# Empty expert tiles at every third place of the order instead of at its end

## The edit

The order of tiles gets its spare places at 3, 6, 9, ..., 21. A table says which places are filled: with n empty tiles in all, the first n of the spare places are empty, and each filled place has its rank among the filled ones. POOL works it out (five small operations) from the count of tiles while DVE goes on; DVE waits for it ahead of the cast of tokens. At an empty place PE skips the up product, the transposes of the hidden rows and, in the next place, the down product. The transposes of the next tile's x are no longer skipped, and ACT and DVE take the next x also at an empty place. The last place is always filled. When a place is filled, PE no longer waits for the count of the last such product ahead of the branch.

```diff
+            pool.iota(iota_tc[:], [[1, TC]], base=1, channel_multiplier=0, **exact).then_inc(route_consts, 1)
+            pool.iota(thirds[:], [[1, TC // 3], [0, 3]], base=0, channel_multiplier=0, **exact).then_inc(route_consts, 1)
+            pool.memset(tile_filled[:, 0:1], 1.0).then_inc(route_consts, 1)
...
+            table = Steps(pool, table_step)
+            pool.wait_ge(route_consts, 8)
+            pool.wait_ge(tiles_counted, 1)
+            table.then(pool.tensor_scalar(spare_tiles[:], tiles_end[:, E - 1:], -1.0, float(SLOT_TILES + 1), ALU.mult, ALU.add))
+            table.then(pool.tensor_scalar(spares_to[:], thirds[:], spare_tiles[:, 0:1], None, ALU.min))
+            table.then(pool.tensor_tensor(out=tile_rank[:], in0=iota_tc[:], in1=spares_to[:], op=ALU.subtract))
+            table.then(pool.tensor_tensor(out=tile_filled[:, 1:], in0=tile_rank[:, 1:], in1=tile_rank[:, :-1], op=ALU.subtract))
+            pool.tensor_tensor(out=tile_slot[:], in0=tile_rank[:], in1=tile_filled[:], op=ALU.mult).then_inc(tiles_placed, 1)
...
 # ACT, an empty place
                 def pass_tile():
-                    if not last:
-                        act.wait_ge(xg_turned, t + 2)
-                        pass_on(act, xT_hi_ready, t + 1)
-                    give_y(t - 1, 1 - r)
+                    take_x(t + 1, 1 - r)
+                    if not first:
+                        give_y(t - 1, 1 - r)
...
 # DVE, routing
-            own.then(dve.tensor_tensor_scan(tiles_end[:], ones8[:], tiles_of[:], 0.0, ALU.mult, ALU.add))
+            dve.tensor_tensor_scan(tiles_end[:], ones8[:], tiles_of[:], 1.0, ALU.mult, ALU.add).then_inc(tiles_counted, 1)
+            dve.wait_ge(tiles_counted, 1)
...
+            dve.wait_ge(tiles_placed, 1)
             own.step(dve.tensor_tensor(cast_token[:, :, 0, :], slot_hi[:].unsqueeze(2).to_broadcast([P, 2 * NT, TC]),
-                                       iota_tc[:].unsqueeze(1).to_broadcast([P, 2 * NT, TC]), ALU.is_equal))
+                                       tile_slot[:].unsqueeze(1).to_broadcast([P, 2 * NT, TC]), ALU.is_equal))
...
-            own.then(dve.tensor_scalar(tile_used[:], tile_e[0:1, :], float(E), None, ALU.is_lt))
+            own.then(dve.tensor_copy(tile_used[:], tile_filled[0:1, :]))
...
 # DVE, an empty place
-                    if not last:
-                        dve.wait_ge(xT_hi_ready, t + 2)
-                        pass_on(dve, xT_lo_ready, t + 1)
-                    take_y(t - 1, 1 - r, first)
+                    take_x(t + 1)
+                    if not begin:
+                        take_y(t - 1, 1 - r, first)
...
 # PE
             def when_used(used, done, n, products, skipped):
-                pe.wait_ge(done, n)
                 pe.nop(nofuse=True)
                 with pe.If(used == 1):
                     products()
                 with pe.Else():
+                    pe.wait_ge(done, n)
+                    pe.nop(nofuse=True)
                     for count in skipped:
                         pe.sem_inc(count, 1)
...
-            def tile(t, r, first=False, last=False, spare=False):
+            def tile(t, r, first=False, last=False, spare=False, spare_before=False):
                 used = is_used(t) if spare else None
                 up(t, used=used)
                 if not last:
-                    turn_x(t + 1, 1 - r, used=used)
-                down(t - 1, first, spare)
+                    turn_x(t + 1, 1 - r)
+                down(t - 1, first, spare_before)
                 turn_hidden(t, used=used)
...
-            with pe.Fori(1, FULL_TILES // 2 - 1) as j:
-                for r in (1, 0):
-                    tile(2 * j + 2 - r, r)
-
-            with pe.Fori(FULL_TILES // 2 - 1, (SLOT_TILES - 3) // 2) as j:
-                for r in (1, 0):
-                    tile(2 * j + 2 - r, r, spare=True)
+            with pe.Fori(0, (SLOT_TILES - 5) // 6) as j:
+                for i in range(3, 9):
+                    tile(6 * j + i, i % 2, spare=i % 3 == 0, spare_before=i % 3 == 1 and i > 3)
             tile(SLOT_TILES - 2, 1, spare=True)
```

More of the change, by code:

```diff
@@ L56 @@
 SLOT_TILES = 2 * T // P + E - 1
-FULL_TILES = 2 * T // P
 TC = SLOT_TILES + 1
@@ L222, in perceiver_layer @@
         tiles_end = route("tiles_end", [P, E])
+        spare_tiles = route("spare_tiles", [P, 1])
+        spares_to = route("spares_to", [P, TC])
+        tile_rank = route("tile_rank", [P, TC])
+        tile_filled = route("tile_filled", [P, TC])
+        tile_slot = route("tile_slot", [P, TC])
+        thirds = route("thirds", [P, TC])
         slot_base = route("slot_base", [P, E])
@@ L328, in perceiver_layer @@
         placed = sem("placed")
+        tiles_counted, table_step, tiles_placed = sem("tiles_counted"), sem("table_step"), sem("tiles_placed")
         block = ctx.enter_context(nc.Block())
@@ L522, in _ @@
             pool.iota(iota128[:], [[1, P]], base=0, channel_multiplier=0, **exact).then_inc(route_consts, 1)
-            pool.iota(iota_tc[:], [[1, TC]], base=0, channel_multiplier=0, **exact).then_inc(route_consts, 1)
+            pool.iota(iota_tc[:], [[1, TC]], base=1, channel_multiplier=0, **exact).then_inc(route_consts, 1)
+            pool.iota(thirds[:], [[1, TC // 3], [0, 3]], base=0, channel_multiplier=0, **exact).then_inc(route_consts, 1)
+            pool.memset(tile_filled[:, 0:1], 1.0).then_inc(route_consts, 1)
             pool.wait_ge(route_consts, 1)
             pool.iota(down8[:], [[-1, E]], base=E, channel_multiplier=0, **exact).then_inc(route_consts, 1)
+            table = Steps(pool, table_step)
[6 more added lines that the diff above has]
+            pool.tensor_tensor(out=tile_slot[:], in0=tile_rank[:], in1=tile_filled[:], op=ALU.mult).then_inc(tiles_placed, 1)
             def gather(t, r, first=False):
@@ L817, in _ @@
             tile(0, 0, first=True)
-            with act.Fori(0, FULL_TILES // 2 - 1) as j:
-                for r in (1, 0):
-                    tile(2 * j + 2 - r, r)
-            with act.Fori(FULL_TILES // 2 - 1, (SLOT_TILES - 3) // 2) as j:
-                for r in (1, 0):
-                    tile(2 * j + 2 - r, r, spare=True)
+            tile(1, 1)
+            tile(2, 0)
+            with act.Fori(0, (SLOT_TILES - 5) // 6) as j:
+                for i in range(3, 9):
+                    tile(6 * j + i, i % 2, spare=i % 3 == 0)
             tile(SLOT_TILES - 2, 1, spare=True)
-            tile(SLOT_TILES - 1, 0, last=True, spare=True)
+            tile(SLOT_TILES - 1, 0, last=True)
             give_y(SLOT_TILES - 1, 0)
@@ L1084, in _ @@
             dve.wait_ge(gated, NT)
-            dve.wait_ge(route_consts, 6)
+            dve.wait_ge(route_consts, 8)
             own.then(dve.tensor_copy(logit[:].rearrange("p i e -> p (i e)"), banks[5][:, 0:NT * E]))
@@ L1144, in _ @@
             dve.sem_inc(casts_ready, 1)
-            own.then(dve.tensor_tensor(tile_cmp[:], iota_tc[:].unsqueeze(2).to_broadcast([P, TC, E]),
+            own.then(dve.tensor_tensor(tile_cmp[:], tile_rank[:].unsqueeze(2).to_broadcast([P, TC, E]),
                                        tiles_end[:].unsqueeze(1).to_broadcast([P, TC, E]), ALU.is_ge))
@@ L1266, in _ @@
             tile(2, 0, first=True)
[L1267 to L1272, removed]
+            with dve.Fori(0, (SLOT_TILES - 5) // 6) as j:
+                for i in range(3, 9):
+                    tile(6 * j + i, i % 2, spare=i % 3 == 0)
             tile(SLOT_TILES - 2, 1, spare=True)
-            tile(SLOT_TILES - 1, 0, last=True, spare=True)
+            tile(SLOT_TILES - 1, 0, last=True)
             take_y(SLOT_TILES - 1, 0)
@@ L1549, in when_used, with turn_x @@
                 pe.nop(nofuse=True)
-            def turn_x(t, r, first=False, used=None):
+            def turn_x(t, r, first=False):
                 pe.wait_ge(gathered[r], 16 * (t // 2) + 16)
@@ L1554, in turn_x @@
                     pe.wait_ge(xT_lo_ready, t)
[L1556 to L1564, removed]
+                for k in range(DC):
+                    last = pe.transpose(banks[5][:, k * P:(k + 1) * P], x_gath[:, r, k * P:(k + 1) * P], ident[:])
+                last.then_inc(xg_turned, 1)
             def is_used(t):
@@ L1657, in _ @@
             tile(2, 0)
-            with pe.Fori(1, FULL_TILES // 2 - 1) as j:
-                for r in (1, 0):
-                    tile(2 * j + 2 - r, r)
-            with pe.Fori(FULL_TILES // 2 - 1, (SLOT_TILES - 3) // 2) as j:
-                for r in (1, 0):
-                    tile(2 * j + 2 - r, r, spare=True)
+            with pe.Fori(0, (SLOT_TILES - 5) // 6) as j:
+                for i in range(3, 9):
+                    tile(6 * j + i, i % 2, spare=i % 3 == 0, spare_before=i % 3 == 1 and i > 3)
             tile(SLOT_TILES - 2, 1, spare=True)
-            tile(SLOT_TILES - 1, 0, last=True, spare=True)
-            down(SLOT_TILES - 1, spare=True)
+            tile(SLOT_TILES - 1, 0, last=True, spare_before=True)
+            down(SLOT_TILES - 1)
```

## The program it belongs to

```python
x = x + _L0_xattn_ref(_layernorm(x), ctx_2048, ...)
x = x + _L0_attn_ref(_layernorm(x), ...)
x = x + _L0_ffn_ref(_layernorm(x), Wg, W1, b1, W2, b2)

def _L0_ffn_ref(input, Wg, W1, b1, W2, b2):      # E = 8, D = 512, H = 1024, TOP_K = 2
    probs = softmax(input @ Wg)
    top_vals, top_idx = top_k(probs, TOP_K)
    top_vals = top_vals / sum(top_vals)
    ...
    h = relu(einsum('ebsd,edh->ebsh', xm, W1) + b1[:, None, None, :])
    y = einsum('ebsh,ehd->ebsd', h, W2) + b2[:, None, None, :]
    return sum(y * moveaxis(scores, -1, 0)[..., None], axis=0)
```

## Baseline

| | |
|---|---|
| median of 3 runs | 575.4 us |
| the profiled execution: own time, span | 575.85 us, 574.1 us |
| PE busy | 464.8 us (81%) |
| DVE busy | 342.2 us (60%) |
| ACT busy | 210.0 us (37%) |
| POOL busy | 154.2 us (27%) |
| PE's share of the chain that ended last | 65% |
| up product, hi by hi (L1584) | x152, 407 ns each |
| scatter (L552), gather (L534) | x23 each |

### Profiler output for the unedited kernel

How to read it: one execution, slowest core, us unless ns; L and a number is a source line. 1 busy time by engine, 2 the same in 40 slices (tenths; PEclk the granted TensorE clock), 3 DMA queues, 4 the chain that set the end, 5 groups by cost and what they waited for, 6 DMA issues and landing times.

```text
span 574.1 us, 10644 instructions
## 1 busy us (share of the span) xinstructions
PE 464.8 (81%) x3130; PEld 363.7 (63%) x3131; DVE 342.2 (60%) x512; ACT 210.0 (37%) x252; POOL 154.2 (27%) x177
## 2 busy tenths in 40 slices
PE   0786896999998999994289999999999999997100
PEld 0563555878765555873168888888888887785100
DVE  3939767684784777887766776662566637431010
ACT  0766553211115555433055444541444525221110
POOL 1538045000001222000212444353343433322321
PEclk9798988999999999995589999999999999998755
DMA  8950002000000000476267898985479867853645
GB/s 276 393 216 1 1 0 115 33 2 1 1 1 1 2 2 2 174 248 202 74 239 231 230 311 264 303 279 160 106 235 315 278 176 219 260 132 107 156 67 164
DMA packets 34500, 85.77 MB, mean 149 GB/s; under 512 B 4928, under 2 KB 4928, under 8 KB 34432
## 3 DMA queue, kind: packets, MB, share of 16 engines
q1 hardware_dynamic: 26608, 71.11, 35.1%
q0 software_dynamic: 5152, 12.06, 10.7%
q10 hardware_dynamic: 2704, 2.12, 1.4%
HBM read 74.54 MB, written 12.85 MB: 152 GB/s over the span
## 4 chain that ended last, share of the span: by engine, by line
PE 65%; DVE 15%; ACT 8%; DMA 5%; issue 4%; POOL 0%; POOLq 0%; PEldq 0%; SPq 0%; DVEq 0%; ACTq 0%
PE bank L1584 19%; PE head_banks L1610 18%; ACT probsT L724 5%; DVE neg_max L1011 4%; PE head_banks L1411 3%; PE head_banks L1437 3%; PE bank L1397 3%; PE head_banks L1629 3%; PE bank L1386 3%; PE bank L1306 2%; PE bank L1508 2%; DMA x_res<-in_x_dram 2%; DMA x_gath<-x_rows,gather_at 2%; DMA sum_rows<-y_sb,add_at 2%; PE head_banks L1558 2%
## 5 line engine op out<-in xcount | busy, mean ns | idle before, releaser
L1036 DVE TENSOR_TENSOR w_lo<-w_raw,w_hi 128x2048 f32 (+1 forms) x32 | 72.5, 2289 | 15.6 <-ACT w_hi L735 15.6
L1584 PE MATMUL bank<-w_hi,xT_hi 128*128 (+1 forms) x152 | 61.8, 407 | 4.1 <-issue 2.6
L1610 PE MATMUL head_banks<-w_hi,hT_hi 128*128 x152 | 61.7, 406 | 3.8 <-DVE hT_lo L1198 3.8
L767 ACT ACTIVATE y_sb<-y_sb,score_col 128x512 f32<-128x512 f32 x23 | 16.6, 723 | 129.8 <-DVE y_sb L1209 129.8
L735 ACT ACTIVATE w_hi<-w_raw 128x2048 f32 (+1 forms) x32 | 60.5, 1912 | 6.8 <-DMA w_raw<-in_L_ffn_W_dram 3.9
L1610 PE MATMUL head_banks<-w_hi,hT_lo 128*128 x152 | 60.1, 396 | 0.0
L1584 PE MATMUL bank<-w_lo,xT_hi 128*128 (+1 forms) x152 | 60.0, 395 | 0.0
L1610 PE MATMUL head_banks<-w_lo,hT_hi 128*128 x152 | 59.8, 393 | 0.0
L1209 DVE TENSOR_TENSOR y_sb<-head_banks,b_row 128x512 f32<-128x512 f32 x23 | 15.9, 692 | 59.5 <-PE head_banks L1610 40.8
L1011 DVE TENSOR_REDUCE neg_max<-head_banks 128x8 f32<-128x2048 f32 x16 | 36.7, 2292 | 20.1 <-PE head_banks L1411 20.1
L1584 PE MATMUL bank<-w_hi,xT_lo 128*128 (+1 forms) x152 | 47.4, 393 | 0.0
(11 more groups left out here) (265 smaller groups left out, 977.5 us busy)
## 6 DMA issues: line engine op xcount, KB each, us to landing
w_raw<-in_L_ffn_W_dram SPq DMA_DIRECT2D x34, 1024.0 KB, 5.8
b_row<-in_L_ffn_b_dram SPq DMA_DIRECT2D x23, 512.0 KB, 5.2
b_row<-in_L_ffn_b_dram SPq DMA_DIRECT2D x23, 256.0 KB, 4.3
ctx_sb<-in_ctx_dram SPq DMA_DIRECT2D x2, 2048.0 KB, 19.2
wq_raw<-in_L_attn_w_qkv_dram SPq DMA_DIRECT2D x4, 768.0 KB, 18.3
sum_rows<-x_res SPq DMA_DIRECT2D x9, 256.0 KB, 4.6
x_res<-in_x_dram SPq DMA_DIRECT2D x2, 1024.0 KB, 9.1
x_rows<-x SPq DMA_DIRECT2D x8, 256.0 KB, 3.0
```

What stands on the lines that cost most here:

```text
L1036: dve.tensor_tensor(w_lo[:, bass.ds(base + q * QCOLS, QCOLS)], w_raw[:, q % 2, :], w_hi[:, bass.ds(base + q * QCOLS, QCOLS)].bitcast(F32), ...
L1584: last = pe.matmul(banks[a], x_part[:, k, :], w[:, bass.ds(s + k * H + a * 512, 512)], start=(k == 0 and x_part is xT_hi and w is w_hi), s ...
L1610: last = pe.matmul(banks[4], h_part[:, k, :], w[:, bass.ds(s + DC * H + k * D, D)], start=(k == 0 and h_part is hT_hi and w is w_hi), stop ...
```

## Forecast, written ahead of the run

TensorE was taken to set the pace through the expert tiles. The tail's 24.2 us saved, less 22.3 us added (16.8 gaps, 4.5 slow stretches, 0.5 each for skipped blocks and table), gave 573 us, range 565 to 583.

## Timing with the edit

Run time went up by 3.3%.

The changed kernel takes 596.4 us (median of 4 runs, 590.35 to 600.13), against 575.3 us of the kernel before. The longest of the four counts as a slow run, and the ratio is that of the other three: 1.033, with a 95% interval of 1.025 to 1.041. It is slower, where a small gain was forecast.

What follows compares the result with a forecast made beforehand.

Steps and rivals of the forecast that it cites:

- slack for the weights: Expert tiles: time an empty place gives ACT, DVE and the DMA; claimed to buy nothing, as no weight wait shows.
- The tail: End of the kernel: scatters of the last empty tiles after the last filled one's; with a filled tile last, 24.2 us less.
- The gaps at the empty places: TensorE at places 3, 6, 9, 12: uncovered waits before the down product and in the next tile, 4.2 us each, 16.8 us.
- slow clock: Down product after a gap: 7.38 us instead of 5.48, recurring in some of four gaps; about 4.5 us added, 7.6 at most.
- skipped blocks on PE's sequencer and the POOL table: Control code on PE, and POOL's table that must end before the cast at 274.44 us; perhaps 0.5 us added each.
- The rival named in the prediction: Every gap brings the slow stretch, each empty place exposes a 2.3 us DVE weight split: about 586 us; slower given 0.34.

## Looking back

### Why the prediction was wrong

The main cause is a part of the change that the prediction left out of its sum: to test every third place and still alternate two buffers, the loop over the places got a body of six places instead of two. On each branch back DVE waits for its code, and at the next branch it waits again. With the same order of places and the loop written out, the kernel took 1.002 times the time before (0.9996 to 1.0044); as changed it takes 1.033 (1.025 to 1.041). So nearly all of the 3.3% comes with the loop, and the order that the change is about has no effect that these runs can measure: written out, it takes 1.002 with the empty places spread and 0.999 (0.996 to 1.001) with them at the end.

Point by point:

- What bounds the stage. The prediction held that TensorE sets the pace and slack for the weights buys nothing. Right as far as the traces show: neither in the kernel before nor as changed or written out does TensorE wait directly for a weight split among the expert tiles, so slack had nothing to shorten.
- The tail, forecast as 24.2 us less. Right: 24.6 us less.
- The gaps at the empty places (3, 6, 9 and 12), forecast as 3.3 us ahead of the down product and 0.9 us ahead of the next hidden rows, 16.8 us for four, and some 4.5 us (at most 7.6) of slow clock behind them. Right in the sum of 21.3: in the changed kernel TensorE waits 2.6 to 3.5 us ahead of the down product and 1.1 us ahead of the hidden rows, and three of the four down products take 7.1 to 7.4 us instead of 5.5, 21.9 us together; written out it is 21.6. Written out, all that the middle costs over the kernel before is 27.3 us, against the forecast 22.3; less the tail's 24.2 in those executions it leaves 3 us of span, and 1 us in the medians.
- The step that failed: "skipped blocks on PE's sequencer and the POOL table add perhaps 0.5 us each" was the whole allowance for control code, 1 us, and it looked at PE and POOL. The time went on DVE's sequencer. At the end of place 8 it stood still for 4.28 us behind the branch back and, after 2.3 us of register reads, for 2.75 us behind the next branch. DVE then passed its count on late, TensorE waited 7.80 us, and the up product behind that ran for 8.2 us, where one behind a wait at the full clock takes 5.75. At the second branch back DVE's next instruction came 2.7 us later, mostly beside a weight split, and a second stop of 1.38 us followed; TensorE waited 2.88 us and ran the next up product in 7.3 us. These places make 13.5 of the 17.0 us by which the stage shrank when the loop was written out: 7.80 - 1.16 us, 2.88 us, and 2.4 + 1.6 us of slow up products. The rest, 3.5 us, was not traced to a cause; most of the other waits are shorter by some tenths, and writing the loop out also turned the numbers that they wait for into constants.
- That the stops are waits for code is shown by the packets of the instruction queue: in all eight stops at the two branches back (two at each, in the changed kernel and with every place computed) DVE goes on 1.3 to 1.6 us after an 8 KB packet has landed. The record of a packet does not say for which engine it is.
- That the stops belong to the long body and not to the empty places is shown twice. With all 23 places computed (620.7 us) the stops came back at both branches back, with 7.6 and 6.5 us of DVE standing still in two stops each, and TensorE, which had every matmul to do, still waited 6.46 and 5.14 us. With bodies of two places, each with its test, they were gone; that kernel's time, 604.3 us, has another price in it: TensorE waited 14.4 us behind the reads and tests of its own sequencer ahead of up products, where it had waited 2.9 us.
- The rival named in the prediction (every gap brings the slow clock, and each empty place exposes a weight split of 2.3 us, 586 us in all) had the direction right, but its parts do not make the loss. Written out, all four gaps do bring the slow clock, and the splits show: TensorE waits 0.5, 1.6 and 1.2 us ahead of the up product behind the three empty places at which DVE has weights to split, and 0 behind the fourth, where it has none. That is 3.2 us in all instead of 9.2, and the kernel stays about 1 us from the one before.

The Trainium skill, page "Runtime: NRT & Kernel Launch", section "Instruction fetch mechanics", says that code is streamed ahead in sequence into a small buffer (32 KiB, or 512 instructions, for most engines, 128 KiB for PE), and that a taken branch to a place outside it stalls until its code has been fetched, one reason why kernels unroll where they can. The traces agree: DVE stops of 2.7 to 4.9 us behind the branch back of the six-place body, and none of over 0.6 us with a body of two places, in straight code, or on PE. How much code DVE's buffer really holds was not measured; the packets beside its stops have 8 KB.

What stays open: the changed kernel's runs spread by 10 us (590 to 600), the written-out ones by 5; whether that is how long the code loads take from run to run was not tried. Nor do the traces show why DVE still stands for some 1.5 us once a packet has landed.

### What to carry to other kernels

Count a loop body's code as a resource of each engine: a change that lengthens the body, here to make a period of three fit two buffers, can make every pass wait for code on one engine (DVE here), and matmuls of other tiles on TensorE do not cover it. Look for it where an engine's sequencer stands still behind a branch, waits for no semaphore, and goes on shortly after a packet of an instruction queue. Another engine shows the loss, as a wait for a count. Before crediting a shorter tail, price what stood beside the moved work: an empty place in the middle cost as much (27.3 us for four, written out) as one at the end (24.2 us for four). Tests on registers cost time where the engine that makes them has no work queued ahead of them; with a test at every place and a spread order TensorE waited 14.4 us by them, with the empty places at the end 8.4.

### What the runs showed of the hardware

- A register read from a table costs PE's and DVE's sequencer 0.31 us, and some 0.7 us until the next one can start; with tests at all 20 places after the third TensorE's waits by "issue" ahead of up products were 8.4 us even with the empty places at the end, against 2.6 us in the kernel before, where the tests begin at place 15.
- Behind a loop's branch back, with a body of six places, DVE stood still for 2.7 to 4.9 us, and for 1.4 to 2.9 us at the next branch, and each time it went on 1.3 to 1.6 us after an 8 KB packet of the instruction queue had landed. With a body of two places 200 us passed without such a packet.
- A gap of about 3 us on TensorE was followed by a down product with a part at the lower clock level (1.2 GHz instead of 2.4) in most cases, and not in all: three of four times in the changed kernel, with a granted clock of 0.77 to 0.79 over the product; the fourth, behind a gap of 3.47 us, had 1.00. With two-place loop bodies, twelve matmuls into an unused bank in the gap kept the clock up (granted clock 1.00 instead of 0.76 over the next down product), and the time stayed the same, 1.0414 against 1.0415; behind the first gap the next up product waited for a count from DVE anyway.
